# Folded and value weights in rows of 2048 and 1024 bytes, set-up products in other PSUM banks, new step lists

**Profiler page.** The page is one execution under the profiler, slowest core; times in us unless marked ns, Lnnn a source line. Parts: engine busy times, 40 slices in busy tenths (PEclk is TensorE's granted clock), DMA queues, the critical chain, the costliest instruction groups (busy, mean ns, idle before and its releaser), DMA issues.

```text
span 153.0 us, 3290 instructions; the slowest of 8 cores (150.5 to 153.0 us)
## 1 busy us (share of the span) xinstructions
PE 142.0 (93%) x1183; PEld 131.2 (86%) x1183; DVE 126.9 (83%) x338; ACT 112.5 (74%) x329; POOL 89.1 (58%) x97
## 2 busy tenths in 40 slices
PE   6988998999999999999999999999999999797980
PEld 4857997999999999999999999889888798475960
DVE  6697499269998767769987998599889999999993
ACT  3014296877797996987599359999989999969640
POOL 2000539396697944299497659752298518953532
PEclk9997899999999999999999999999999999999999
DMA  3999998000000011001001000000000000100121
GB/s 43 234 318 239 297 349 294 22 0 4 2 0 0 4 34 34 2 4 36 0 0 39 0 0 0 4 2 0 0 4 0 0 4 0 66 7 4 34 103 69
DMA packets 5056, 8.62 MB, mean 56 GB/s; under 512 B 688, under 2 KB 2736, under 8 KB 5040
## 3 DMA queue, kind: packets, MB, share of 16 engines
q1 hardware_dynamic: 5040, 8.41, 18.5%
HBM read 7.36 MB, written 1.05 MB: 55 GB/s over the span
## 4 chain that ended last, share of the span: by engine, by line
PE 70%; DVE 19%; DMA 3%; issue 3%; ACT 2%; SPq 1%; POOLq 0%; POOL 0%
PE ps L419 63%; DMA adjT<-in_adjT 3%; DVE mx L1178 3%; DVE pr L1172 3%; DVE pr L1193 2%; PE ps L673 1%; PE ps L732 1%; PE ps L763 1%; ACT pr L945 1%; PE ps L758 1%; DVE hT L1086 1%; DVE ctx_rest L1203 1%; DVE bhT L1060 1%; DVE st L1222 1%; PE ps L512 1%
## 5 line engine op out<-in xcount | busy, mean ns | idle before, releaser
L1281 POOL TENSOR_TENSOR x<-x,rows 128x512 f32<-128x512 f32 x16 | 21.3, 1347 | 7.5 <-PE ps L419 7.5
L945 ACT ACTIVATE pr<-pr,mx 128x128 f32<-128x128 f32 x64 | 24.9, 401 | 0.6 <-DVE mx L1178 0.6
L1326 POOL TENSOR_TENSOR pr<-pr,den 128x512 f32<-128x512 f32 x14 | 14.4, 1044 | 8.1 <-DVE den L1183 8.0
L1126 DVE TENSOR_TENSOR z_rest<-ps,z_high 128x512 fp32r<-128x512 f32 x16 | 10.7, 685 | 3.6 <-ACT z_high L902 3.0
L1313 POOL TENSOR_TENSOR rstd<-var,neg_half 128x2 f32<-128x2 f32 x12 | 8.9, 750 | 7.4 <-DVE var L1115 7.1
L1271 POOL TENSOR_TENSOR xT_rest<-xT,xT_high 128x512 fp32r<-128x512 f32 x4 | 5.2, 1311 | 13.5 <-ACT xT_high L841 13.5
L945 ACT ACTIVATION_READ_ACCUMULATOR pr<-pr,mx 128x1 f32 x64 | 12.7, 199 | 0.0
L1120 DVE TENSOR_SCALAR x<-x,st,rstd 128x256 f32<-128x256 f32 x24 | 9.7, 450 | 2.9 <-POOL rstd L1313 2.6
L1308 POOL TENSOR_TENSOR up_rest<-upT,up_high 128x512 fp32r<-128x512 f32 x8 | 10.3, 1291 | 2.8 <-ACT upT L912 2.8
L1172 DVE SCALAR_TENSOR_TENSOR pr<-ps,adjB 128x512 f32<-128x512 f32 x16 | 10.6, 681 | 1.3 <-PE ps L419 1.2
L1178 DVE TENSOR_REDUCE mx<-pr 128x4 f32<-128x512 f32 x16 | 10.6, 676 | 0.1
(11 more groups left out here) (212 smaller groups left out, 545.0 us busy)
## 6 DMA issues: line engine op xcount, KB each, us to landing
split<-in_weights SPq DMA_DIRECT2D x4, 512.0 KB, 12.7
xT<-in_xT SPq DMA_DIRECT2D x4, 256.0 KB, 9.9
x<-in_x SPq DMA_DIRECT2D x4, 256.0 KB, 14.6
out_x<-x SPq DMA_DIRECT2D x8, 128.0 KB, 1.7
split<-in_weights SPq DMA_DIRECT2D x1, 516.0 KB, 7.7
folded<-in_weights SPq DMA_DIRECT2D x2, 257.0 KB, 5.3
adjT<-in_adjT SPq DMA_DIRECT2D x4, 128.0 KB, 5.5
rows<-in_rows SPq DMA_DIRECT2D x1, 512.0 KB, 11.0
```

The costliest lines, as they stand in the source:

```text
L945: act.activation(pr[s][:, b, k, :], pr[s][:, b, k, :], ACT.Exp, bias=mx[s][:, b, k:k + 1], accum_out=den[s][:, b, 0, k:k + 1]).then_inc(ex ...
L1126: dve.tensor_tensor(part_rest[s][:], halves(s, k), part[s][:], ALU.subtract).then_inc(done, 1)
L1281: pool.tensor_tensor(t[s][:], t[s][:], row.unsqueeze(1).broadcast_to([P, GB, D]), ALU.add).then_inc(done, 1)
L1326: pool.tensor_tensor(pr[s][:, b, heads], pr[s][:, b, heads], den[s][:, b, 1, heads].unsqueeze(2).broadcast_to([P, HB, P]), ALU.mult).then_ ...
```

**Starting point.**

| what | before |
|---|---|
| time, median of 3 runs | 155.38 us (154.94 to 156.24) |
| profiled execution | 154.76 us, span of its slowest core (core 7) 153.0 us |
| spans of the 8 cores | 150.5 to 153.0 us |
| TensorE busy | 142.0 us, 93% of the span |
| VectorE busy | 126.9 us, 83% |
| ScalarE busy | 112.5 us, 74% |
| GpSimd busy | 89.1 us, 58% |
| DMA | 5056 packets, 8.62 MB, 688 of them under 512 B |
| chain of waits that ended last | TensorE 70%, VectorE 19%, DMA 3%, issue 3%, ScalarE 2% |

**Task.**

```python
def attention(x, adj):                       # layer 0
    q, k, v = x @ Wq.T + bq, x @ Wk.T + bk, x @ Wv.T + bv
    w = adj * exp(q @ k.T)
    return (w / w.sum(axis=2)) @ v
def gcn(x, adj):                             # layer 1
    x = relu(adj @ (x @ W1) + b1)
    x = relu(adj @ (x @ W2) + b2)
    return adj @ (x @ W3) + b3
def hyper(x, adj):                           # layer 2, H = (adj != 0)
    conv = lambda x, W, b: Dn * (H @ (Be * (H.T @ (x @ W.T)))) + b
    h = layer_norm(relu(conv(x, Wup, bup)), gamma, beta)
    return conv(h, Wdown, bdown) + x
def mha(x, adj):                             # layer 3, 8 heads of 32
    s = (q @ k.T) * 32 ** -0.5 * (2 * adj)
    return (softmax(s) @ v) @ Wo.T + bo
for layer in (attention, gcn, hyper, mha):
    x = layernorm(x + layer(x, adj))
```

**Modification.** The host no longer puts the query bias and a column of zeros between the two folded weights, and no longer pads the value weight. A folded half is loaded in rows of 2048 bytes (2056 before) and the value weight in two rows of 1024 bytes for each partition (one of 2064 before). VectorE clears the padding and copies the bias column in a new step, `set_bias`, for which `set_att` now waits. `set_att` writes the banks of stream 2, and `set_down` and `set_wo` those of stream 3; before, it was the other way round. The lists of all engines are new. The same products, additions and loads are done.

```diff
           ("bqk3", 2 * C, 1), ("bv3", C, 1)]
-FOLDED = [("Wqk0", C, D + 2 + D)]
+FOLDED = [("Wqk0", C, 2 * D)]
+FOLD = 2 * D + 8
 SPLIT = [("W1", C, D), ("W2", C, D), ("W3", C, D), ("WupT", C, HID), ("WdownT", HC, D + 2), ("Wqk3T", C, 2 * D),
          ("Wv3T", C, D), ("WoT", C, D), ("Wv0T", C, D + 2)]
-WEIGHTS = BIASES + FOLDED + SPLIT
+WEIGHTS = BIASES + FOLDED + SPLIT[:-1] + [("Wv0T", C, D)]
...
-    "PE": [("keep_busy", 0), ("keep_busy", 1), ("keep_busy", 2), ("gram", 0), ("set_att", 0), ("set_vec", 0),
-        ("gram", 1), ("keep_busy", 3), ("gram_turn", 0), ("set_down", 0), ("gram_turn", 1), ("att_v", 0),
-        ("att_v", 1), ("set_wo", 0), ("att_t", 0), ("gram", 2), ("att_t", 1), ("gram", 3), ("gram_turn", 2),
-        ("att_scores", 0), ("att_scores", 1), ("att_v", 2), ("att_out_high", 0), ("gram_turn", 3),
-        ("att_out_high", 1), ("att_out", 0), ("att_v", 3), ("att_out", 1), ("att_t", 2), ("att_t", 3),
-        ("att_scores", 2), ("att_scores", 3), ("gcn_ax", 0), ("gcn_ax", 1), ("att_out_high", 2), ("gcn_1_high", 0),
...
-    "DVE": [("set_reps", 0), ("incidence", 0), ("incidence", 1), ("degrees", 0), ("set_rep", 0), ("gram_scale", 0),
-        ("incidence", 2), ("set_vec", 0), ("set_column", 0), ("rest_att", 0), ("degrees", 1), ("rest_Wv0T", 0),
-        ("gram_scale", 1), ("set_down", 0), ("set_wo", 0), ("incidence", 3), ("degrees", 2), ("gram_scale", 2),
-        ("degrees", 3), ("gram_scale", 3), ("att_exp", 0), ("att_exp", 1), ("att_out", 0), ("att_out", 1),
...
-        ("mha_scores00", 3), ("mha_scores01", 3), ("mha_max00", 3), ("mha_max01", 3), ("mha_div10", 2),
-        ("mha_scores10", 3), ("mha_div11", 2), ("mha_scores11", 3), ("mha_ctx", 1), ("mha_max10", 3),
-        ("mha_turn0", 2), ("mha_wo0", 1), ("mha_div00", 3), ("mha_max11", 3), ("mha_turn1", 2), ("mha_wo1", 1),
-        ("mha_div01", 3), ("x3_stats0", 1), ("last_div0", 3), ("mha_div10", 3), ("x3_stats1", 1), ("mha_ctx", 2),
+    "PE": [("keep_busy", 0), ("keep_busy", 1), ("set_att", 0), ("gram", 0), ("set_vec", 0), ("keep_busy", 2),
+        ("keep_busy", 3), ("gram_turn", 0), ("gram", 1), ("att_v", 0), ("gram_turn", 1), ("set_down", 0), ("gram", 2),
...
-    "ACT": [("high_att", 0), ("high_Wv0T", 0), ("gram_turn", 0), ("x_high", 0), ("x_high", 1), ("gram_turn", 1),
-        ("att_v", 0), ("adj_high", 0), ("adj_high", 1), ("att_v", 1), ("v0_high", 0), ("v0_high", 1), ("att_t", 0),
-        ("x_high", 2), ("x_high", 3), ("att_t", 1), ("gram_turn", 2), ("high_W1", 0), ("high_W2", 0), ("att_exp", 0),
-        ("att_exp", 1), ("e0_high", 0), ("e0_high", 1), ("adj_high", 2), ("gram_turn", 3), ("att_v", 2),
...
-    "SP": [("load_bv3", 0), ("load_adjT", 0), ("load_folded", 0), ("load_adjT", 1), ("load_folded", 1),
-        ("load_adjT", 2), ("load_Wv0T", 0), ("load_WdownT", 0), ("load_xT", 0), ("load_xT", 1), ("load_WoT", 0),
-        ("load_rows", 0), ("load_adjT", 3), ("load_xT", 2), ("load_xT", 3), ("load_W2", 0), ("load_WupT", 0),
-        ("load_x", 0), ("load_x", 1), ("load_Wqk3T", 0), ("load_x", 2), ("load_x", 3), ("load_W3", 0),
...
+    "PE": [("keep_busy", 0), ("keep_busy", 1), ("set_att", 0), ("gram", 0), ("set_vec", 0), ("keep_busy", 2),
+        ("keep_busy", 3), ("gram_turn", 0), ("gram", 1), ("att_v", 0), ("gram_turn", 1), ("set_down", 0), ("gram", 2),
+        ("att_v", 1), ("set_wo", 0), ("att_t", 0), ("att_t", 1), ("gram", 3), ("att_scores", 0), ("gram_turn", 2),
+        ("att_scores", 1), ("gram_turn", 3), ("att_v", 2), ("att_v", 3), ("att_out_high", 0), ("att_out_high", 1),
+        ("att_out", 0), ("att_out", 1), ("att_t", 2), ("att_t", 3), ("att_scores", 2), ("att_scores", 3),
+        ("gcn_ax", 0), ("gcn_ax", 1), ("gcn_1_high", 0), ("att_out_high", 2), ("gcn_1", 0), ("att_out", 2),
+        ("gcn_1_high", 1), ("gcn_1", 1), ("att_out_high", 3), ("att_out", 3), ("gcn_2s_high", 0), ("gcn_2s_high", 1),
...
+    "DVE": [("set_key_bias", 0), ("set_rep", 0), ("set_bias", 0), ("set_reps", 0), ("incidence", 0), ("incidence", 1),
+        ("degrees", 0), ("set_column", 0), ("rest_att", 0), ("gram_scale", 0), ("set_vec", 0), ("rest_Wv0T", 0),
+        ("degrees", 1), ("gram_scale", 1), ("incidence", 2), ("incidence", 3), ("set_down", 0), ("set_wo", 0),
+        ("degrees", 2), ("gram_scale", 2), ("degrees", 3), ("gram_scale", 3), ("att_exp", 0), ("att_exp", 1),
+        ("rest_W1", 0), ("att_out", 0), ("att_out", 1), ("x0_means", 0), ("x0_stats", 0), ("x0_means", 1),
...
+        ("x3_stats1", 0), ("mha_max10", 2), ("mha_max11", 2), ("mha_turn1", 1), ("x3_norm0", 0), ("x3_norm1", 0),
+        ("mha_scores00", 3), ("mha_scores01", 3), ("mha_max00", 3), ("mha_turn0", 2), ("mha_div10", 2),
+        ("mha_scores10", 3), ("mha_div11", 2), ("mha_ctx", 1), ("mha_max01", 3), ("mha_max10", 3),
+        ("mha_scores11", 3), ("mha_div00", 3), ("mha_turn1", 2), ("mha_wo0", 1), ("mha_wo1", 1), ("mha_max11", 3),
+        ("mha_div01", 3), ("last_div0", 3), ("x3_stats0", 1), ("mha_div10", 3), ("mha_ctx", 2), ("x3_stats1", 1),
...
+    "ACT": [("high_att", 0), ("x_high", 0), ("high_Wv0T", 0), ("x_high", 1), ("gram_turn", 0), ("adj_high", 0),
+        ("gram_turn", 1), ("att_v", 0), ("v0_high", 0), ("x_high", 2), ("att_v", 1), ("v0_high", 1), ("x_high", 3),
+        ("att_t", 0), ("att_t", 1), ("att_exp", 0), ("gram_turn", 2), ("att_exp", 1), ("gram_turn", 3),
+        ("adj_high", 1), ("high_W1", 0), ("e0_high", 0), ("e0_high", 1), ("adj_high", 2), ("att_v", 2), ("att_v", 3),
...
+    "SP": [("load_bv3", 0), ("load_folded", 0), ("load_adjT", 0), ("load_folded", 1), ("load_adjT", 1),
+        ("load_Wv0T", 0), ("load_xT", 0), ("load_xT", 1), ("load_WdownT", 0), ("load_adjT", 2), ("load_adjT", 3),
+        ("load_xT", 2), ("load_WoT", 0), ("load_xT", 3), ("load_rows", 0), ("load_W2", 0), ("load_x", 0),
+        ("load_WupT", 0), ("load_x", 1), ("load_x", 2), ("load_Wqk3T", 0), ("load_W3", 0), ("load_x", 3),
...
@@ -279,14 +279,14 @@
         rest["att"] = sb("att_rest", [P, C, D], F32R)
         biases = sb("biases", [P, width(BIASES)])
 
-        folded = over("folded", [P, width(FOLDED)], home[NS - 2]["x1"])
+        folded = over("folded", [P, C, FOLD], home[NS - 2]["x1"])
         reps = over("reps", [P, 2 * C + HC, P], home[NS - 1]["x1"])
-        for place, names in ((biases, BIASES), (folded, FOLDED), (split, SPLIT)):
+        for place, names in ((biases, BIASES), (split, SPLIT)):
             at = 0
             for name, chunks, cols in names:
                 w[name] = place[:, at:at + chunks * cols].rearrange("p (c n) -> p c n", c=chunks)
                 at += chunks * cols
-        wq0, wk0, w_down, w_o = w["Wqk0"][:, :, 0:D + 2], w["Wqk0"][:, :, D + 2:], w["WdownT"], w["WoT"]
+        wk0, wq0, w_down, w_o = folded[:, :, 0:D], folded[:, :, D:2 * D + 2], w["WdownT"], w["WoT"]
         bq0, bk0, b_g1, b_g2, b_up = w["bq0"], w["bk0"], w["b1"], w["b2"], w["bup"]
         gam, bet, b_qk, b_v3 = w["gamma"], w["beta"], w["bqk3"], w["bv3"]
         rep_bq, rep_bv, rep_down = 0, C, 2 * C
@@ -354,7 +354,7 @@
         ctx_done = sem("ctx_done"); ctx_ready = sem("ctx_ready"); ctx_rest_ready = sem("ctx_rest_ready"); wo_done = sem("wo_done")
 
         ADDED = NS - 2
-        both_out = ps[:, 2 * NS - 2:2 * NS, 0:D]
+        both_out = ps[:, 2 * NS - 4:2 * NS - 2, 0:D]
 
         block = ctx.enter_context(nc.Block())
 
@@ -378,13 +378,15 @@
 
             def load(first, last):
                 columns = block_of(at[first], ends[last])
+                if first == "Wv0T":
+                    sp.dma_start(w[first][:, :, 0:D], columns.rearrange("p (c n) -> p c n", c=C)).then_inc(weights_in[last], 16)
+                    return
                 place = biases[:] if first == "bq0" else split[:, at[first] - at["W1"]:ends[last] - at["W1"]]
                 sp.dma_start(place, columns).then_inc(weights_in[last], 16)
 
             def load_folded(o):
-                size = width(FOLDED) // C
-                begin = at["Wqk0"] + o * size
-                sp.dma_start(folded[:, o * size:(o + 1) * size], block_of(begin, begin + size)).then_inc(folded_in[o], 16)
+                begin = at["Wqk0"] + o * 2 * D
+                sp.dma_start(folded[:, o, 0:2 * D], block_of(begin, begin + 2 * D)).then_inc(folded_in[o], 16)
 
             def load_xT(s):
                 sp.dma_start(xT[s][:], A["xT"][s]).then_inc(xT_in[s], 16)
@@ -456,10 +458,11 @@
 
 
             def set_att(s):
+                pe.wait_ge(column_ready, 1)
                 for o in range(C):
                     pe.wait_ge(folded_in[o], 16)
                     for m in range(C):
-                        last = mm(bank(NS - 1, m)[:, 0:D + 2], wk0[:, o, chunk(m)], wq0[:, o, :], o, C)
+                        last = mm(bank(NS - 2, m)[:, 0:D + 2], wk0[:, o, chunk(m)], wq0[:, o, :], o, C)
                 last.then_inc(att_mm, 1)
 
 
@@ -479,7 +482,7 @@
                 pe.wait_ge(landed["WdownT"], 16)
                 pe.wait_ge(reps_ready, 1)
                 for f in range(HC):
```

(72 more changed lines are left out.)

13 lines of the change are left out of this document (removed), and 128 rows, old and new, of the table ORDER.

**Predicted.** Start-up was taken to bound the kernel where the change acts, through loads and the set-up chain, and VectorE its end. Sum: 0.8 + 0.7 + 0.4 - 0.4 = 1.5 us, from 155.4 to 153.9 us, range 151.0 to 156.4 us.

**Outcome.** Faster: a run takes 3.2% less time than it did.

The changed kernel is faster: ratio 0.9679 to the kernel before, 95% interval 0.9618 to 0.9740. The median of its four executions is 152.78 us (150.46 to 154.89), that of the kernel before on the same chip 155.16 us (154.75 to 156.24). In two of the four executions one core ran at a mean clock of 0.963 and ended at 153 us; the ratio leaves those two out, and 150.73 and 150.46 us remain. So on this chip 0.9679 tells of the changed kernel without that fall; the medians of all executions are 1.5% apart. On a second chip the same kernel took 152.02 us (151.87 to 152.31) beside 154.94 us for the kernel before, ratio 0.978, interval 0.9727 to 0.9832.

What follows compares the result with a forecast made beforehand.

Steps and rivals of the forecast that it cites:

- the clock: Start, 12 to 16 us: clock 0.65 loses 1.4 us; shorter waits and moved filler win back half, 0.7 us.
- the end: From 125 us: VectorE, busy 14.79 of 15 us, limits; shifted softmax steps take 0.4 us off the gain.
- Waits at the start: Start: waits of 0.47 us (second folded half) and 0.81 us (vector constants) mostly go, 0.8 us gained.
- The input landing earlier: Start: down weight loaded behind the first two transposed inputs; 0.4 us gained for the input landing earlier.
- The row ends of 8 bytes: Loads at the start: folded weights move ahead of the adjacency and lose 8-byte row ends; no separate size given.
- The other side: Start: nine filler products ahead, TensorE idles sooner, 5.7 us more at clock 0.65 costs 2.0 us; slower by over 1%: 0.16.

**Why the prediction was right in its direction and wrong in its size.**

I forecast 153.9 us from 155.4 us, a gain of 1% with a range down to 151.0 us. Measured was a ratio of 0.9679, a gain of 3.2%: 150.73 and 150.46 us in the two executions in which no core's clock fell. Two steps failed: the clock, priced at 0.7 us where it was worth 1.7 us, and the end, priced at 0.4 us lost where 1.4 us were won. In spans of the slowest cores, 153.0 us before and 148.9 us after (without core 6 after), the 4.1 us are 1.7 us for the clock, 1.0 us for all else in the start, and 1.4 us for what follows the attention scores.

**The main cause.** The order of the loads and the step lists of the start changed together: the first transposed input is loaded ahead of the down weight, VectorE makes the vector constants ahead of the incidence of stream 2, filler stands in front of the second graph product, and the down weight's products stand behind the first value products. In the slowest core the attention scores end at 34.3 us instead of 37.0 us, and 1.7 of these 2.7 us are a clock that no longer falls. Which of the moved steps does how much was not tried apart. On a further chip this start alone, with the later lists of before, took 153.18 us beside 154.88 us. Each half of it by itself costs time: all new lists with the old order of loads took 156.34 us beside 154.94 us, the new order of loads with the old lists 158.96 us beside 154.67 us, since an engine then waits at the head of its list for data that now come late: ScalarE 2.46 us for the first input in the one, VectorE 2.13 us for the adjacency of stream 2 in the other. The second part of the gain are the later lists: 111.4 us became 109.8 us between the last score product and the last output product, and on that further chip all new lists took 151.94 us, 1.2 us of time on top of the 1.7 us of the start. Without the new start they gave nothing (155.60 us beside 154.88 us).

**Waits at the start, forecast 0.8 us.** I counted 0.81 us of waiting for the vector constants and 0.47 us for the second folded half as mostly saved. Neither was. The constants come at 11.57 us in core 5 after and at 11.81 us in core 7 before; filler covers the wait, and the second graph product behind it starts at 12.29 us instead of 12.10 us. For the folded half core 5 waits 1.09 us, though that half comes 0.7 us earlier (7.92 against 8.58 us), since fewer filler products stand ahead of it. An earlier landing was taken for a shorter wait. Over all cores but the fallen one, TensorE's idle time between 4 and 16 us is 1.0 us before and after.

**The input landing earlier, forecast 0.4 us.** Cores whose clock holds end the scores at 34.6 and 34.8 us before and at 33.1 to 34.3 us after, about 1.0 us earlier. That is near the 0.8 + 0.4 us of these two terms, but by luck, as the waits of the first term were not saved. The traces point to two other sources. A wait of 0.6 us for VectorE's scaled graph products, between 20 and 28 us, stands in every core before and in none of the seven after. And in the two cores before whose clock held, twelve filler products at the head took 5.4 and 5.5 us; nine of them take 3.9 to 4.2 us, and the three that went to a later place take 0.7 us there. How much the earlier input itself gives was not tried apart.

**The clock, forecast 0.7 us.** This step was mis-sized by more than a factor of two. I counted the dip between 12 and 16 us, 4 x 0.35 = 1.4 us, and took half of it. All of it came back in seven of eight cores: the clock in these 4 us was 0.65 in core 7 before and 1.00 after. The dip also went on behind 16 us, at 0.92 until 20 us, 0.3 us more: 1.7 us in all. The slowest core sets the time, so a dip that no core has any more counts in full. The 2.3 us of span between core 4 (150.7 us) and core 7 (153.0 us) are not the price of the clock alone, as core 7 was 0.7 us behind before it fell. Filler tests the same term without earlier work behind it. With filler products in one wait of the old kernel, or in both, no core fell to 0.50 in the start of the profiled execution, but over ten executions each the ratios were 0.9961 and 0.9968, with intervals that reach 1 (0.9913 to 1.001 and 0.9932 to 1.0004). The two executions with filler at one wait in which every core kept a mean clock of 0.985 or more took 153.18 and 153.30 us, 1.6 to 1.7 us below the kernel before, and the new start with the later lists of before took the same 153.18 us. So a held clock may be most of what the start gave on that chip; the runs do not part the two. The new start gave it in all four executions (152.91 to 153.31 us), the filler in two of ten.

**The end, forecast 0.4 us lost.** This step failed in its sign. I read VectorE's 14.79 busy of 15 us as a limit that new orders could only disturb, and said that the last lists change little. But TensorE was busy only 12.47 of those 15 us, and its waits were named in the trace: 1.5 us for VectorE's copy of turned probabilities, 0.6 us for ScalarE's value copy. The new lists put a turn of another stream in between, the waits from 36 us on shrank from 2.6 us (core 4 before) to 1.4 us (core 3 after), and the stretch from the last score product to the last output product became 1.6 us shorter, of which what follows it took 0.2 us back. This cause is read from the traces and lists; only the lists behind the attention scores as a whole were tried.

**The row ends of 8 bytes, counted as part of the change at the start.** The prediction lets the folded weights lose 8-byte row ends. There were no packets of 8 bytes to lose: 688 packets are under 512 B before and after. The new lists with rows of 2056 and 2064 bytes had a ratio of 0.9794, the changed kernel on another chip 0.978.

**The other side, 157.4 us.** It had the right mechanism: with only nine filler products ahead, TensorE idles sooner and the clock falls through all of the set-up. In the profiled execution of the changed kernel core 6 waited 1.63 us for the second folded half and then ran at 0.50 from 9 to 18 us. One more of the four executions has the same core at the same mean clock of 0.963, without a trace. They took 154.83 and 154.89 us, not more, since the rest was won all the same; on the two other chips the new start never took more than 153.31 us.

**What to carry to other kernels.**

Where every engine walks a fixed list, the order of loads and the order of steps are one design: price a change of one against what stands at the head of the other lists, for half of a good pair was here slower than no change (156.34 and 158.96 us beside 154.94 and 154.67 us). A wait that filler covers is not yet time saved: look whether what stands behind it starts earlier. A stage in which one engine is busy 99% can still shrink if the trace names what another engine waits for in it: read the waits, not the busy share. And price a clock dip by the windows of the slowest core until the clock is back at 1.00 (here 1.4 + 0.3 us), in full if the change removes it from all cores; the difference to a core without the dip (2.3 us here) also holds what the slow core lost before it.

**What the runs showed of the hardware that was not expected.**

A clock between the two levels. On the second chip the granted clock of the changed kernel is 0.81, between the levels of 1.2 and 2.4 GHz, from about 21 us on. Windows of core 1 there (third last column the clock):

```profile
24.00:28.00 4.00, 4.00 (x32) 4.00 (x31) 2.56 (x4) 3.53 (x12) 2.17 (x3) 0.81 0.62 238
...
36.00:40.00 4.00, 4.00 (x35) 4.00 (x34) 2.98 (x9) 2.92 (x8) 2.27 (x3) 0.96 0.01 2
```

TensorE had been busy without a gap since 16 us, and from 40 to 125 us, at 1.00, it is busy 84.3 of 85 us. Here cores 0 to 3 (die 0) stood at 0.81 until about 37 us and cores 4 to 7 (die 1) until about 28 us, and the scores ended at up to 35.4 us instead of 34.3 us. In the two profiled executions on the first chip no core stood at 0.81, and the ratio was 0.9679 there and 0.978 here. The Trainium skill, page "TensorE: Matmul & The Clock Gate", section "Seeing it yourself", describes a peak-current limit that takes a whole die to 13/16 of the clock. The level agrees with this trace (13/16 = 0.8125). The die agrees in some traces: with filler at one wait of the old kernel, cores 0 to 3 stood at 0.83 to 0.85 from 20 to 24 us and cores 4 to 7 at 1.00. In others only two cores of a die stood at it, as in the kernel with the new lists and the old order of loads. Its cores 1 and 3, both of die 0, from 28 to 32 us:

```profile
28.00:32.00 4.00, 4.00 (x36) 4.00 (x35) 1.97 (x7) 4.00 (x12) 2.97 (x4) 1.00 0.00 0
...
28.00:32.00 4.00, 4.00 (x32) 4.00 (x31) 1.88 (x3) 3.78 (x12) 2.30 (x4) 0.81 0.00 0
```

Core 0 goes with core 1 and core 2 with core 3. The page says that it is held while the load lasts; in the changed kernel it ended after some 7 to 16 us while TensorE stayed busy. In both points the measurement decides.

A fall without a long wait. In the kernel before TensorE of core 7 was idle 1.28 us in all between 8 and 12 us, in pieces of 0.81 us at most, and then fell to 0.50. Six of the eight cores fell so. The two others were idle for 0.4 and 0.8 us at the same place and held 1.00, while core 5, idle for 0.8 us there as well, fell to 0.60 in the next 4 us. The reverse happened too: with the new lists and the old order of loads, cores 5 and 6 were idle for 2.4 of the 4 us from 12 to 16 us and held 1.00. The idle time alone does not tell which core falls.

The loads fill the start. After the change core 5 moves 296 GB/s from 8 to 12 us, 303 from 12 to 16, 231 from 16 to 20 and 345 from 20 to 24 us, with the mean busy share of the DMA engines at 0.92 to 1.03. What is loaded earlier is paid by what is loaded later: with the new order of loads under the old lists, VectorE waited 2.13 us for the adjacency of stream 2. The Trainium skill, page "DMA: Bandwidth & Descriptors", section "Bandwidth", puts a core's share at about 358 GB/s when both cores of a memory domain stream. Core 5 stays below it, but core 1 of the same execution moved 384 GB/s from 16 to 20 us, so over 4 us one core can take more, and the measurement decides.
